# Attention and ternary-FFN layer on 8 cores: order of the first projection steps, place of the weight mean, and place of attention's last tail

### Which function is being tuned?

```python
def attn(x, w_qkv, w_out, b_out, logit_scale):
    q, k, v = (split_heads(t) for t in jnp.split(x @ w_qkv, 3, axis=-1))   # 16 heads of 64
    qn, kn = q / max(norm(q), EPS), k / max(norm(k), EPS)
    attn = softmax((qn @ kn.T) * exp(min(logit_scale, LOG100)))
    return merge_heads(attn @ v) @ w_out + b_out
def ffn(x, W1, b1, W2, b2):
    quantize = lambda W: clip(round(W / (mean(abs(W)) + EPS)), -1, 1)
    return relu(x @ quantize(W1).T + b1) @ quantize(W2).T + b2
xn = layernorm(x)                          # x: 4 x 4096 x 1024
return x + attn(xn, ...) + ffn(xn, ...)    # d_ff = 4096
```

### Which lines change?

- `layernorm` is cut in two, `statistics` and `normalise`. Both first tiles have their statistics taken before either is normalised. ScalarE runs one square root on a constant before anything else, and the exponential of the logit scale moves behind the first splits.
- Step 0 starts when the first half of its weights is split, does four of its eight row blocks, and only then transposes x tile 1 and waits for the second half.
- Pieces of w_qkv are split one place ahead: piece 2 before the loop, piece j + 3 where piece j + 2 was. x tile 3 is normalised earlier within step 0. The addition of the two bias rows moves to step 3.
- The sums of |W| start two steps earlier and follow each other a little more closely; their mean is computed in steps NS - 8 to NS - 4 of 160 instead of after the last one.
- On VectorE the tail of attention's last unit runs after z tile 1 instead of ahead of z tile 0. The sync engine no longer waits for that tail before its first loads for the FFN.

```diff
@@ -112,6 +112,7 @@
     ones32 = SB("ones32", [128, 32], BF16)
     rcol1 = SB("rcol1", [128, 2], F32)
     rcol2 = SB("rcol2", [128, 2], F32)
+    sdwarm = SB("sdwarm", [128, 1], F32)
     grow = SB("grow", [1, 1], F32)
     g2row = SB("g2row", [1, 1], F32)
     gacc = SB("gacc", [128, 66], F32)
@@ -251,9 +252,12 @@
     XT_AT[0], XT_AT[1] = 2, 3
 
     NWP = 16
-    WP_AT = {s: 2 + s // 2 for s in range(0, 4 * 7, 2)}
-
-    GAM_AT = {step0[1] + 8 + 2 * n - n // 32: n for n in range(64)}
+    WP_AT = {s: 3 + s // 2 for s in range(0, 4 * 6 + 2, 2)}
+
+    GAM_AT = {step0[1] + 6 + (19 * n) // 10: n for n in range(64)}
+
+
+    MEAN_AT = {NS - 7 + j: j for j in range(4)}
 
     def wpiece(j):
 
@@ -351,10 +355,10 @@
             c, cg = GROUPS[g]
             if cg == chunk_groups(c)[0] and c < OC:
                 store_xn(c)
-            store_group(g)
             if g < 4:
                 load_wpiece(2 * g + 6)
                 load_wpiece(2 * g + 7)
+            store_group(g)
             if g == 4:
                 store_wo(12)
                 load_wpiece(14)
@@ -425,9 +429,6 @@
                 e.dma_start(out=a8(dst), in_=r3(srcx[c])).then_inc(d_cx[c % 2], 16)
 
         e.wait_ge(t_av, NT)
-        e.wait_ge(t_tail, NU)
-        e.wait_ge(v_at, NU)
-        e.wait_ge(s_at, NU)
         load_cxn(0)
         e.wait_ge(d_q2st, 16 * 40)
         e.dma_start(out=a8(wq1r), in_=wq1s).then_inc(d_w1, 16)
@@ -482,19 +483,35 @@
                 mm = e.transpose(tr_ps[n % 2][:, i * 128:(i + 1) * 128], qk32[n % 3][:, i * 128:(i + 1) * 128], ident)
             mm.then_inc(t_tr, 1)
 
+        def weight_mean(j):
+
+            if j % 2 == 0:
+                e.wait_ge(v_gsum, 2)
+                if j == 0:
+                    e.wait_ge(v_xl, 8 * NCH)
+                else:
+                    e.wait_ge(v_gr, 3)
+                e.matmul(ps_x[0:1, 0:1], gacc[:, 64 + j // 2:65 + j // 2], onescol, start=True, stop=True).then_inc(t_gam, 1)
+            else:
+                e.wait_ge(v_gr, 3 * (j // 2) + 2)
+                e.matmul(ps_x[:, 1:2], ones_r, g2row[:], start=True, stop=True).then_inc(t_gam, 1)
+
         e.wait_ge(d_const, 48)
         x_transposes(0)
-        x_transposes(1)
         for s, (c, cg, t) in enumerate(STEPS):
             if cg == chunk_groups(c)[0]:
                 e.wait_ge(v_xl, 2 * (4 * c + t + 1))
             if c == 0 and t == 0:
-                e.wait_ge(v_wlo, 2 * (cg + 1))
+                e.wait_ge(v_wlo, 2 * cg + 2 if s else 1)
             if s >= 4 and STEPS[s - 4][1] < 4:
                 e.wait_ge(s_cp, QK_BEFORE[s - 4] + 1)
             elif s >= 4:
                 e.wait_ge(v_vl, V_BEFORE[s - 4] + 1)
             for dc in range(8):
+                if s == 0 and dc == 4:
+
+                    x_transposes(1)
+                    e.wait_ge(v_wlo, 2)
                 xh = xth[c % 2][:, dc * CH + t * 128: dc * CH + (t + 1) * 128]
                 xl = xtl[c % 2][:, dc * CH + t * 128: dc * CH + (t + 1) * 128]
                 wh, wl = w_hi[cg][:, dc * 512:(dc + 1) * 512], w_lo[cg][:, dc * 512:(dc + 1) * 512]
@@ -505,17 +522,8 @@
                 qk_transposes(s - 2)
             if s in XT_AT:
                 x_transposes(XT_AT[s])
-
-
-        for i, col in ((0, 64), (1, 65)):
-            e.wait_ge(v_gsum, 2)
-            if i == 1:
-                e.wait_ge(v_gr, 3)
-            else:
-                e.wait_ge(v_xl, 8 * NCH)
-            e.matmul(ps_x[0:1, 0:1], gacc[:, col:col + 1], onescol, start=True, stop=True).then_inc(t_gam, 1)
-            e.wait_ge(v_gr, 3 * i + 2)
-            e.matmul(ps_x[:, 1:2], ones_r, g2row[:], start=True, stop=True).then_inc(t_gam, 1)
+            if s in MEAN_AT:
+                weight_mean(MEAN_AT[s])
 
 
         def scores(T):
@@ -638,7 +646,7 @@
         e.wait_ge(d_const, 48)
         e.tensor_scalar_min(out=scale_b[:], in0=scale_b[:], scalar1=LOG100).then_inc(v_ls, 1)
 
-        def layernorm(tile):
+        def statistics(tile):
             b = tile % 2
             e.wait_ge(d_x[b], 16 * (tile // 2 + 1))
             for half in range(2):
@@ -646,6 +654,9 @@
                            in_=xnat[b][:, 512 * half:512 * half + 512]).then_inc(v_bn, 1)
             e.wait_ge(v_bn, 2 * tile + 2)
             e.bn_aggr(out=mv[b][:], in_=bnst[b][:]).then_inc(v_ag, 1)
+
+        def normalise(tile):
+            b = tile % 2
             e.wait_ge(s_sd, tile + 1)
             e.reciprocal(out=rstd[b][:], in_=rstd[b][:]).then_inc(v_rs, 1)
             e.wait_ge(v_rs, tile + 1)
@@ -718,18 +729,40 @@
                                    in1=stage(0, g).rearrange("p (a j) -> p a j", a=4)[:, :, tok],
                                    op0=ALU.mult, op1=ALU.subtract).then_inc(v_vl, 1)
 
-        layernorm(0)
-        layernorm(1)
+        def weight_sums():
+            e.wait_ge(s_gam, 64)
+            e.tensor_reduce(out=gacc[:, 64:65], in_=gacc[:, 0:32], axis=AX.X, op=ALU.add).then_inc(v_gsum, 1)
+            e.tensor_reduce(out=gacc[:, 65:66], in_=gacc[:, 32:64], axis=AX.X, op=ALU.add).then_inc(v_gsum, 1)
+
+        def weight_mean(j):
+            i, rc = j // 2, (rcol1, rcol2)[j // 2]
+            e.wait_ge(t_gam, j + 1)
+            if j % 2 == 0:
+                e.tensor_scalar(out=grow[:], in0=ps_x[0:1, 0:1], scalar1=1.0 / (FF * D), scalar2=EPS_Q,
+                                op0=ALU.mult, op1=ALU.add).then_inc(v_gr, 1)
+                e.wait_ge(v_gr, 3 * i + 1)
+                e.tensor_scalar_mul(out=g2row[:], in0=grow[:], scalar1=0.5).then_inc(v_gr, 1)
+            else:
+                e.tensor_copy(out=rc[:, 0:1], in_=ps_x[:, 1:2])
+                e.tensor_scalar_mul(out=rc[:, 1:2], in0=ps_x[:, 1:2], scalar1=-1.0).then_inc(v_gr, 1)
+
+        statistics(0)
+        statistics(1)
+        normalise(0)
+        normalise(1)
         w_low(0)
         x_low(0)
         w_low(1)
         x_low(1)
-        layernorm(2)
-        e.wait_ge(d_brow, 32)
-        e.tensor_add(out=bias_b[:], in0=bias_b[:], in1=brow_t[:]).then_inc(v_btot, 1)
+        statistics(2)
+        normalise(2)
+        w_low(2)
         for s, (c, cg, t) in enumerate(STEPS):
             if cg < 4:
                 qk_squares(s)
+            if s == 0:
+                statistics(3)
+                normalise(3)
             if s >= 2 and STEPS[s - 2][1] < 4:
                 qk_low(s - 2)
             if cg < 4:
@@ -738,25 +771,19 @@
                 v_low(s)
             if s in XT_AT:
                 x_low(XT_AT[s])
-            if s == 0:
-                layernorm(3)
+            if s == 3:
+                e.wait_ge(d_brow, 32)
+                e.tensor_add(out=bias_b[:], in0=bias_b[:], in1=brow_t[:]).then_inc(v_btot, 1)
             if s in LN_AT:
-                layernorm(LN_AT[s])
+                statistics(LN_AT[s])
+                normalise(LN_AT[s])
             if s in WP_AT:
                 w_low(WP_AT[s])
-
-        e.wait_ge(s_gam, 64)
-        e.tensor_reduce(out=gacc[:, 64:65], in_=gacc[:, 0:32], axis=AX.X, op=ALU.add).then_inc(v_gsum, 1)
-        e.tensor_reduce(out=gacc[:, 65:66], in_=gacc[:, 32:64], axis=AX.X, op=ALU.add).then_inc(v_gsum, 1)
-        for i, rc in ((0, rcol1), (1, rcol2)):
-            e.wait_ge(t_gam, 2 * i + 1)
-            e.tensor_scalar(out=grow[:], in0=ps_x[0:1, 0:1], scalar1=1.0 / (FF * D), scalar2=EPS_Q,
-                            op0=ALU.mult, op1=ALU.add).then_inc(v_gr, 1)
-            e.wait_ge(v_gr, 3 * i + 1)
-            e.tensor_scalar_mul(out=g2row[:], in0=grow[:], scalar1=0.5).then_inc(v_gr, 1)
-            e.wait_ge(t_gam, 2 * i + 2)
-            e.tensor_copy(out=rc[:, 0:1], in_=ps_x[:, 1:2])
-            e.tensor_scalar_mul(out=rc[:, 1:2], in0=ps_x[:, 1:2], scalar1=-1.0).then_inc(v_gr, 1)
+            if s == NS - 8:
+                weight_sums()
+            if s in MEAN_AT:
+                weight_mean(MEAN_AT[s])
+
         e.wait_ge(v_gr, 6)
 
         def quantise(n, part):
@@ -808,10 +835,6 @@
             if kt in QUANT_AT:
                 j, part = QUANT_AT[kt]
                 quantise(2 * u + j, part)
-        for j in range(4):
-            rden_piece(NU - 1, j)
-        product(NU - 1)
-        attn_low(NU - 1)
 
 
         for t in range(NZ):
@@ -825,6 +848,12 @@
             for nh in range(2):
                 o = slice(nh * 512, (nh + 1) * 512)
                 e.tensor_add(out=zb[b][:, o], in0=xob[b][:, o], in1=zreg[b][:, o]).then_inc(v_z, 1)
+            if t == 1:
+
+                for j in range(4):
+                    rden_piece(NU - 1, j)
+                product(NU - 1)
+                attn_low(NU - 1)
 
 
         for c in range(OC):
@@ -849,9 +878,6 @@
 
 
     def scalar_program(e):
-        e.wait_ge(v_ls, 1)
-        e.activation(out=scale_b[:], in_=scale_b[:], func=AF.Exp).then_inc(s_ls, 1)
-
         def x_std(tile):
             b = tile % 2
             e.wait_ge(v_ag, tile + 1)
@@ -909,16 +935,24 @@
```

(10 more changed lines are left out.)

### Where does the old version spend its time?

One profiled execution on the slowest core, in us unless ns is written; L12 is line 12 of the kernel. 1 busy time (PEld: TensorE's weight loads), 2 busy tenths in 40 slices (PEclk: granted clock), 3 DMA queues, 4 the chain that ended last, 5 costly groups with the idle time before them and its releaser, 6 DMA issues.

```text
span 3803.9 us, 65768 instructions; the slowest of 8 cores (3780.2 to 3803.9 us)
## 1 busy us (share of the span) xinstructions
PE 3754.0 (99%) x25800; PEld 1597.7 (42%) x25800; DVE 2116.8 (56%) x2605; ACT 1599.0 (42%) x1972; POOL 50.8 (1%) x100
## 2 busy tenths in 40 slices
PE   7999999999999999999999999999989999999999
PEld 3444454444333333333333333333334444444444
DVE  6564464443688888888888888888722101011110
ACT  3323333332566666666666666666401303021120
POOL 0000000000000000000000000000000000000000
PEclk9899999999999999999999999999999999999999
DMA  6554343434302011020202102020153001010000
GB/s 174 145 150 144 121 117 108 128 117 131 101 29 84 29 46 45 24 84 29 75 22 80 33 22 77 29 82 19 34 176 122 1 34 34 23 45 12 34 1 34
DMA packets 116413, 265.56 MB, mean 70 GB/s; under 512 B 6928, under 2 KB 72592, under 8 KB 110736
## 3 DMA queue, kind: packets, MB, share of 16 engines
q1 hardware_dynamic: 102288, 211.01, 17.6%
q0 software_dynamic: 13824, 50.34, 4.7%
HBM read 181.63 MB, written 79.69 MB: 69 GB/s over the span
## 4 chain that ended last, share of the span: by engine, by line
PE 97%; DVE 1%; DMA 1%; SPq 0%; issue 0%; ACT 0%; DVEq 0%; ACTq 0%
PE ps_wa L502 11%; PE ps_wb L502 11%; PE ps_wa L538 10%; PE ps_wc L552 10%; PE ps_av L552 10%; PE ps_wb L538 9%; PE ps_wa L615 6%; PE ps_wc L630 6%; PE ps_wb L615 6%; PE ps_x L562 4%; PE ps_wc L562 3%; PE ps_av L630 3%; PE ps_x L630 3%; PE ps_wa L600 2%; PE ps_wb L600 2%; PE ps_wc L482 1%
## 5 line engine op out<-in xcount | busy, mean ns | idle before, releaser
L799 DVE SCALAR_TENSOR_TENSOR alo<-a 128x1024 bf16<-128x1024 f32 x1024 | 1206.4, 1219 | 297.9 <-ACT a L964 297.0
L964 ACT ACTIVATE a<-ps_wa,consts 128x1024 f32<-128x1024 f32 x512 | 570.1, 1114 | 590.4 <-PE ps_wa L538 589.3
L964 ACT ACTIVATE a<-ps_wb,consts 128x1024 f32<-128x1024 f32 x512 | 567.0, 1107 | 0.2 <-PE ps_wb L538 0.2
L986 ACT ACTIVATE hh_sb<-ps_wa,b1cs 128x512 bf16<-128x512 f32 x64 | 44.0, 687 | 638.0 <-PE ps_wa L615 638.0
L834 DVE SCALAR_TENSOR_TENSOR hl_sb<-h32b,hh_sb 128x512 bf16<-128x512 f32 x128 | 88.7, 693 | 358.0 <-ACT h32b L988 358.0
L552 PE MATMUL ps_av<-a,vph 128*64 128x512 bf16 x1024 | 206.3, 400 | 0.9 <-DVE alo L799 0.9
L552 PE MATMUL ps_wc<-a,vph 128*64 128x512 bf16 x1024 | 206.6, 401 | 0.0
L538 PE MATMUL ps_wa<-qph,kth 64*128 64x512 f16 x1024 | 200.2, 388 | 1.9 <-ACT a L964 1.4
L552 PE MATMUL ps_wc<-a,vpl 128*64 128x512 bf16 x1024 | 199.4, 387 | 0.0
L552 PE MATMUL ps_av<-a,vpl 128*64 128x512 bf16 x1024 | 199.3, 387 | 0.0
L502 PE MATMUL ps_wa<-wkvh,xth 128*128 128x512 bf16 x512 | 197.7, 386 | 0.1
(11 more groups left out here) (158 smaller groups left out, 6176.6 us busy)
## 6 DMA issues: line engine op xcount, KB each, us to landing
xnat<-x_all POOLq DMA_DIRECT2D x32, 512.0 KB, 5.8
wt<-W1T POOLq DMA_DIRECT2D x32, 512.0 KB, 6.4
wt<-W2T POOLq DMA_DIRECT2D x32, 512.0 KB, 5.9
wt<-W1T SPq DMA_DIRECT2D x8, 2048.0 KB, 15.4
wt<-W2T SPq DMA_DIRECT2D x32, 512.0 KB, 3.6
wst<-w_qkv SPq DMA_DIRECT2D x12, 1024.0 KB, 8.5
kscr_hi<-stg_h SPq DMA_DIRECT2D x16, 512.0 KB, 3.3
kscr_lo<-stg_l SPq DMA_DIRECT2D x16, 512.0 KB, 5.2
```

The costliest lines, as they stand in the source:

```text
L799: e.scalar_tensor_tensor(out=alo[T % 6][:], in0=a32[T % 6][:], scalar=1.0 / HALF_UP, in1=a32[T % 6][:].bitcast(BF16)[:, 1:2048:2], op0=ALU ...
L964: e.activation(out=a32[T % 6][:], in_=ps_s[T % 2][:], func=AF.Exp, scale=1.0 / (QKS * QKS), bias=exp_bias).then_inc(s_exp, 1)
L986: e.activation(out=hh_sb[:, ft * CH:(ft + 1) * CH], in_=hslots[ft % 4], func=AF.Relu, bias=b1c[:, ft:ft + 1])
```

### How fast was the old version?

| what | value |
|---|---|
| time, median of 3 runs | 3793.9 us (lowest 3791.15) |
| profiled execution: its own time | 3805.75 us |
| its span on the slowest core (core 5) | 3803.9 us |
| spans of the eight cores | 3780.2 to 3803.9 us |
| TensorE matmul busy | 3754.0 us (99%) |
| VectorE / ScalarE busy | 2116.8 us (56%) / 1599.0 us (42%) |
| TensorE in the chain that ended last | 97% |
| TensorE busy from 0 to 24 us / 24 to 60 us (core 5) | 5.67 us / 28.14 us |
| TensorE busy from 2765 to 2790 us (core 5) | 14.13 us, granted clock 0.81 |

### Faster or slower?

Run time went down by 0.65%.

The changed kernel took 3770.59 us (median of 4 runs, lowest 3766.81) against 3796.43 us for the kernel before in the same comparison: a ratio of 0.9935, 95% interval 0.9916 to 0.9955, so 0.65% faster.

A forecast was written before the change was run, and what follows sets the result against it. The prediction took TensorE, 97% of the chain that ended last, to bound the kernel, so only its idle time could go: 10.9 + 4 + 8.5 = 23.4 us off 3793.9 us gives 3770.5 us, range 3755 to 3788 us.

The forecast's parts named there:

- z: Output projection: without the sync queue's wait, TensorE's 10.9 us idle before z tile 4 should all go.
- projection's end: Between last projection step and first scores, a 5.5 us gap: moving the weight mean under the steps saves about 4 us.
- start: Kernel's beginning: TensorE's waits of 5.7 us for w_qkv low parts and 4.8 us for x tile 1 shrink by 8.5 us.
- half of step 0 on the first half of the weights: First projection step: starting on half the weights saves some 3 us of the 4.8 us wait for x tile 1.
- The other side: Denser start brings the slowest core more low clock: some 40 us lost, about 3811 us; slower by over 2%: chance 0.02.

### Why was the prediction right?

The main cause is a queue that stood still: the sync engine waited for attention's last tail before its first FFN loads, and a small load that z needed stood behind them. The output projection (z), from its first matmul to the FFN's first, took 180.6 us before and 168.5 us after (medians of the profiled cores). With the tail's old place on VectorE put back in the changed kernel, so that at z only the three waits are gone, z took 168.5 us as well and the kernel no longer than the changed one (3759.1 against 3760.9 us, by the median span of an undisturbed die). With the three waits put back in the changed kernel it took 22.6 us more; some 10 us of that come from the tail, which stood later there. The part at z alone took 12.9 us off the kernel before, out of 22.4 us in all.

The prediction said 3770 us, in a range of 3755 to 3788 us; 3770.6 us were measured. Its sum was z 10.9, projection's end 4, start 8.5, together 23.4 us.

*z: mechanism right, 1.2 us too small.* The prediction took 10.9 us, core 5's wait in front of z tile 4, and nothing else. z fell by 12.1 us in the medians of the profiled cores and the time by 12.9 us with this part alone. The wait was 9.0 to 11.3 us on the cores at full clock (median 10.0 us), and the rest is the clock: on core 7 of the kernel before TensorE was granted 0.50 from 2761 to 2766 us, when it was idle, still 0.50 from 2767 to 2770 us, behind the wait, and 1.00 from 2771 us on. The matmuls of the 128x512 form took up to 634 ns at the lower of the clock's two levels (1.2 GHz) and 379 ns at the higher (2.4 GHz), and the tile behind the wait took 12.3 us instead of 10.4 us. So 10.0 + 1.9 = 11.9 us of the 12.1 us are accounted for. The table of the time before had shown it: core 5's granted clock from 2765 to 2790 us was 0.81, a mean over both levels. The Trainium skill, page "TensorE: Matmul & The Clock Gate", section "Part 1: The HAM clock gate", says that an idle TensorE falls to 1.2 GHz and that activity releases it; the trace agrees. A wait of TensorE is therefore to be priced with what runs slowly after it, here 1.9 us.

*z: the tail's new place.* The prediction named the queue's wait as the cause and counted nothing for the tail's place behind z tile 1. Rightly so: that place gave nothing by itself.

*Projection's end: the gap right, the gain too large.* 4 us were forecast for moving the weight mean under the last steps. The gap to the first scores fell by 3.6 us, from 5.95 to 2.33 us, but with this part alone the kernel took only 2.5 us less. The prediction took the moved work as free. It is not: the mean's small matmuls now stand between the last steps, and from the start of step 149 to the start of the last step TensorE takes 55.26 us instead of 53.98 us, 1.3 us more, in each profiled kernel that has them there.

*Start: the size right, its make-up wrong.* 8.5 us were forecast, 7.8 us measured with the start alone. The step that failed is the one by which half of step 0 on the first half of the weights saves some 3 us. It starts TensorE some 3 us earlier, but with the splits of the weights put back and this kept, at most 0.4 us of it was left by step 24, and the last projection matmul started at 941.0 us against 939.9 us before, the mean's 1.3 us included. That the whole term came out right is luck. What made the size right was a term that was missed: on cores at full clock TensorE also waited 5.9 us, in three places, for low parts of the later pieces (`wkvl`, the key and value weights). The rows of core 5 did not show it: that core was granted 0.81 just then, and had no such wait. On core 7 the splits ahead took away 5.7 + 5.9 = 11.6 us of waits for weights. The 4.8 us for x tile 1 became 3.8 us ahead of step 0, and 2.6 us at the splits of w_out, and 2.3 + 2.0 us ahead of transposes of x tiles, came anew.

*The other side came, but small.* The prediction feared that a denser start brings a stretch at a low clock to the slowest core, and 3811 us. In the profiled execution of the changed kernel cores 4 to 7 were granted 0.81 from about 953 to 968 us and cores 6 and 7 once more from 1403 to 1417 us. That is an estimated 3 us each time (15 us at 0.81), and attention took 1771.4 us on core 7, the slowest, against 1765.6 us on core 0. But these stretches lie in attention, which the change leaves alone, and the profiles of the three kernels with the new start and one piece put back have none; nothing ties them to the start. In the changed kernel's three executions near 3770 us no core's mean clock was below 0.995.

*The base.* The forecast was taken off 3793.9 us, which lies 10.6 us above an undisturbed die's median of 3783.3 us. That the changed kernel's 3770.6 us lie about as far above its own 3760.9 us is what let the subtraction come out to the microsecond, and that is luck; 22.4 us is the gain, and 23.4 us were forecast.

### What carries over to other kernels?

In a queue that issues in program order, look at what stands behind a wait, not only at what the wait is for: a 0.5 MB load was late here because 8 MB of loads ahead of it waited for values that none of them touched. Ask of each wait in such a queue which address it protects.

Read the waits on a core at full clock as well as on the slowest one; a core at a low clock hides waits for data, and a forecast made from its rows leaves them out. And work that is moved ahead in one queue needs its own buffers ahead too: the w_out pieces, with one buffer, gave 2.6 us back.

Work moved out of a gap into a stretch where the engine is busy is not free if it runs on that same engine: of the 3.6 us by which the gap shrank, the mean's matmuls took 1.3 us back.

### What did the runs show of the hardware?

*An issue can be long.* On the sync engine the issue of a load took 0.33 to 0.58 us as a rule, but behind 4 MB of `wq1r` and 3 MB of other loads the 1 MB load of `cxnl` took 11.5 us to issue (11.9 us in the changed kernel, 7.4 and 10.0 us in two others), and the 0.5 MB load of x behind it 9.3 us, and 16.6 us until it was used. So a queue with much ahead of it delayed not only the data but also the engine that issues. What held the issue is not shown.

*A clock between the two levels, on two cores of a die.* In the profile of the kernel before the granted clock of cores 4 and 5 was near 0.81 from 60 to 210 us and rose again while TensorE was busy without a gap; that of cores 6 and 7, on the same die, was 0.94 to 1.00. Windows of 30 us, core 4 and then core 7 (us, busy time and instructions of TensorE, its weight loads, VectorE, ScalarE, GpSimd; granted clock; DMA share; GB/s):

```profile
90.00:120.00 30.00, 30.00 (x128) 14.39 (x127) 20.05 (x37) 10.05 (x17) 0.53 (x1) 0.81 0.41 123
...
240.00:270.00 30.00, 30.00 (x155) 15.41 (x153) 20.00 (x44) 10.12 (x23) 1.58 (x3) 1.00 0.57 177
```

```profile
90.00:120.00 30.00, 28.94 (x149) 14.81 (x148) 22.40 (x44) 11.34 (x20) 0.53 (x1) 1.00 0.41 123
```

It cost some 20 us: the last projection matmul of cores 4 and 5 started at 960.3 and 960.5 us, the others' at 937.7 to 940.9 us. The Trainium skill, page "TensorE: Matmul & The Clock Gate", section "Seeing it yourself", tells of a limiter that takes a whole die to 13/16 of the clock once three of its cores run dense matmuls and holds it while the load lasts. The level agrees with the 0.81 here. The rest does not: two cores of the die had it and the other two did not, it ended under full load, and in the changed kernel eight cores at dense matmuls kept a mean of 0.995 to 0.999. There the level came for some 15 us at a time, on cores 4 to 7 near 953 us and on cores 6 and 7 near 1403 us, with TensorE busy before, during and after. What sets it off here stays open.
